# Splitting the third product of a graph layer: four blocks with A.T stationary and spans of 420 and 422 columns

## The chip, the cores and the metric

The kernel runs on one core of a Trainium2 chip. The metric is the device time of one execution in microseconds (us); the median of the runs is given. TensorE multiplies, ScalarE and VectorE prepare its operands and empty its accumulators, GpSimd does small work on single columns, and SyncE (SP) issues most of the transfers.

## The reference

The inputs are x (1354 x 512) and a symmetric, normalised adjacency matrix adj (1354 x 1354), both 32-bit floats.

```python
h = jnp.maximum(_layernorm(x, axis=-1), 0.0)
# inside the layer, with A = Coefficient2 = adj:
s = (A + A.T) * 0.5
s = s + jnp.eye(s.shape[0])
deg = jnp.sum(s, axis=1)
dinv = jnp.where(deg > 0, deg ** (-0.5), 0.0)
adj_n = dinv[:, None] * s * dinv[None, :]
y = Coefficient2 @ adj_n
y = y @ h
return x + y
```

The kernel computes it from the right. It forms g, which is h with its rows scaled by dinv (and by factors of 2 that cancel), then z = dinv * ((A + A.T + 2I) g), and at last x + A z. Both products have a matrix of 1354 x 1354 on one side and 512 columns on the other.

## The kernel before

The 1354 rows are cut into 11 row blocks of 128, the last with 74 rows. To keep the precision of 32-bit floats, each operand is held in two parts, a head (rounded to the format fp32r) and a rest (what the rounding left), and three products of parts are summed: head x head, head x rest and rest x head. For the last row block (k = FULL) two products are enough, since unused rows of its tiles carry the rest. So an output block takes 10 x 3 + 2 = 32 matmuls (32 pairs of a row block and two parts).

**Stages.** After some warming matmuls (L697), the first stage (`step` and `tail_step`, L644 to L670) makes the first 8 row blocks of z, one row block of the input after the other, as it is loaded and prepared. The second stage (`second`, L672) makes the last three row blocks of z from columns that were kept. The third stage (`third`, L681, called from L706 to L727) makes the result; its matmuls are all recorded at L690.

**The third stage.** The result has 1354 rows and 512 columns. `UPRIGHT` (384, from `upright = 3 * P` in `kernel`) of the rows are made upright, with a block of A.T as the stationary operand (128 columns of it, which are 128 rows of A) and all 512 columns of z moving: 3 output blocks (`UB`) of 128 x 512. The other 970 rows (`TURNED`) are made turned, with a block of z stationary (128 of its 512 columns) and a span of columns of A.T moving: 4 output blocks (`DB`) for each span. `GROUPS` names the order: a turned group of 512 columns (`PIECE`), the upright group, and a turned group of the 458 columns that are left. An output block lies in a PSUM bank of its own; groups 0 and 2 use banks 4 to 7, and group 1 banks 0 to 2 (`out_bank`, L198).

Within a group the loop runs over the 11 row blocks k, in them over the output blocks j, and in them over the pairs of parts. Only in the last group the last two row blocks (from `K_SPLIT` = 9) run inside j, so that an output block ends after the other and is added and sent while TensorE goes on.

**Pieces.** What comes from A.T in group and row block is a piece: ScalarE copies it into a ring as head (`head_piece`, L379, recorded at L382) and VectorE subtracts that to get the rest (`rest_piece`, L556, recorded at L560, or L516 for the last row block). The ring holds 9 pieces (`PIECES`). A piece waits until TensorE has finished the piece 9 before it (`wait_piece_free`, L202). The first 9 are made during the second stage, the others while the third runs, in one queue on each of the two engines. TensorE waits for the rest of a piece before each row block (L708).

**Results.** When the last row block of an output block is done, VectorE adds the residual x from SBUF (`results`, L574, recorded at L583) and SP sends the sum (L249 to L257). VectorE does it in its own queue, ahead of the rest of the piece that comes 9 row blocks later. The residuals are loaded by two transfers (L247 and L248) once the second stage is done, into memory that g held; VectorE waits for both before the tenth piece (L630). Turned results go out as out_t, with columns of the result as rows, upright ones as out_n.

The lines that set the groups, and the loop that runs them:

```python
UB = UPRIGHT // P
GROUPS = ((True, UPRIGHT, PIECE), (False, 0, UPRIGHT), (True, UPRIGHT + PIECE, TURNED - PIECE))
OUTPUTS = [DB if turned else UB for turned, _, _ in GROUPS]
...
if GROUPS[group][0]:
    stationary, moving = z[0:r, k, parts[0], j * P:(j + 1) * P], both[0:r, parts[1], 0:w]
else:
    stationary, moving = both[0:r, parts[0], j * P:(j + 1) * P], z[0:r, k, parts[1], :]
```

Of the kernel before, what the change touches and what calls it, by code (L numbers as in the profile page):

```python
# [4 lines left out]
P = 128  # L5


def graph_layer(nc: bass.Bass, x: bass.AP, A: bass.AP, AT_in: bass.AP, x_t: bass.AP, out_t: bass.AP, out_n: bass.AP):
# [20 lines left out]
    D, TURNED = out_t.shape  # L29
    UPRIGHT = out_n.shape[0]  # L30
# [13 lines left out]
    PIECE = 512  # L44
    PER_SLOT = 3
    UB = UPRIGHT // P
    GROUPS = ((True, UPRIGHT, PIECE), (False, 0, UPRIGHT), (True, UPRIGHT + PIECE, TURNED - PIECE))
    OUTPUTS = [DB if turned else UB for turned, _, _ in GROUPS]
    MADE = [sum(OUTPUTS[:k]) for k in range(len(GROUPS) + 1)]
    K_SPLIT = 9  # L50
# [18 lines left out]
    with ctx:  # L69
# [104 lines left out]
        PIECES = PER_SLOT * SLOTS  # L174
        NPIECES = len(GROUPS) * NB

# [12 lines left out]
        def piece(q):  # L189

            group, k = divmod(q, NB)
            _, c0, w = GROUPS[group]
            slot = (C_SECOND + q // PER_SLOT) % SLOTS
# [4 lines left out]
        def out_bank(group, j):  # L198
            turned, _, w = GROUPS[group]
            return bank[4 * ((group + 1) % 2) + j][:, 0:w if turned else D]  # L200
# [14 lines left out]
        def _(sp):  # L215
# [32 lines left out]
            sp.dma_start(x_res_n[:, :, :], x[0:UPRIGHT, :].rearrange("(b p) d -> p b d", p=P)).then_inc(res_done, 16)  # L248
            for group, (turned, c0, w) in enumerate(GROUPS):  # L249
                for j in range(OUTPUTS[group]):  # L250
# [507 lines left out]
```

## Time and profile before

| | before |
|---|---|
| median of 3 runs | 173.75 us (173.69 to 173.77) |
| the profiled execution | 173.72 us |
| its span, first to last instruction | 171.9 us |
| instructions | 2042 |
| matmuls and as many weight loads | 727, of which 352 in the third stage |
| third stage, first to last start of a matmul | 91.08 to 168.47 us |
| granted clock of TensorE over the span | 1.00 |

The profile is of one execution. "PE" is TensorE's matmuls and "PEld" its weight loads, which are recorded apart and overlap the matmuls. Matmuls overlap each other as well and their ends are modelled, so the spacing of starts tells what one costs, not its recorded length. "128*128 128x458" means a stationary operand of 128 rows and 128 columns and a moving one of 128 rows and 458 columns. Times in rows are us from the span's start; means and lengths of single instructions are in ns.

### The profile page before, as it was taken

What the parts mean: (1) busy time and instruction counts of PE and PEld (TensorE: products, weight loads), DVE (VectorE), ACT (ScalarE), POOL (GpSimd) and SP (SyncE); (2) the same over time, 40 slices, a digit from 0 to 9 for tenths busy, and PEclk for the clock granted to TensorE, in tenths of its full rate; (3) what the DMA queues carried; (4) which work ended last, traced back from release to release, by engine and by line L of the source; (5) the groups of instructions that cost most, each with busy time, mean ns of one, the idle gap of its engine ahead of it and who ended that gap; (6) DMA issues with size and microseconds to landing.
All of it is one profiled execution on the core that took longest, in us unless ns stands there. A gap on an engine that the chain in (4) does not pass through costs nothing.

```text
span 171.9 us, 2042 instructions
## 1 busy us (share of the span) xinstructions
PE 166.0 (97%) x727; PEld 136.1 (79%) x727; DVE 89.6 (52%) x190; ACT 76.6 (45%) x144; POOL 29.4 (17%) x55
## 2 busy tenths in 40 slices
PE   6799999999999999999999999999999999999992
PEld 5568888878888888876788888888888889999991
DVE  1598888888988879935145051214622337100022
ACT  2947888889888747813426121211233222100000
POOL 5122455554444620000000000000000000000000
PEclk9999999999999999999999999999999999999999
DMA  5999999999992000000014920000600004000014
GB/s 157 408 405 405 404 413 409 413 409 404 401 238 57 0 0 2 0 0 4 0 35 127 412 106 0 4 0 0 244 0 0 4 0 183 0 0 0 0 35 187
DMA packets 8567, 25.20 MB, mean 147 GB/s; under 512 B 899, under 2 KB 1923, under 8 KB 8557
## 3 DMA queue, kind: packets, MB, share of 16 engines
q1 hardware_dynamic: 8125, 24.38, 38.0%
q10 hardware_dynamic: 432, 0.69, 1.2%
q8 instruction: 6, 0.10, 0.3%
q14 instruction: 4, 0.03, 0.1%
HBM read 22.14 MB, written 2.77 MB: 145 GB/s over the span
## 4 chain that ended last, share of the span: by engine, by line
PE 76%; DVE 11%; issue 4%; POOL 3%; DMA 3%; SPq 0%; DVEq 0%; POOLq 0%
PE bank L690 45%; PE bank L642 31%; DVE S L457 4%; POOL power L296 3%; DMA AT<-in_adj_t_dram 3%; DVE S_hi L462 2%; DVE ring L512 1%; DVE g_scale L480 1%; DVE base L471 1%; DVE g L531 1%; DVE S L440 0%; DVE y_out L583 0%; DVE S_hi L449 0%; SPq L230 0%; DVE ring L503 0%
## 5 line engine op out<-in xcount | busy, mean ns | idle before, releaser
L642 PE MATMUL bank<-g,ring 128*128 128x512 f32 (+1 forms) x352 | 80.7, 391 | 0.3 <-DVE g L531 0.2
L642 PEld LDWEIGHTS bank<-g,ring 128*128 128x128 f32 (+1 forms) x352 | 64.5, 184 | 16.5 <-ACT ring L363 0.6
L690 PE MATMUL bank<-ring,z 128*128 128x512 f32 (+3 forms) x256 | 56.1, 380 | 0.0
L690 PEld LDWEIGHTS bank<-ring,z 128*128 128x128 f32 (+1 forms) x256 | 48.2, 188 | 7.7
L382 ACT CAST ring<-AT 128x512 fp32r<-128x512 f32 (+2 forms) x33 | 18.2, 570 | 41.0 <-PE bank L690 41.0
L560 DVE TENSOR_TENSOR ring<-AT,ring 128x512 fp32r<-128x512 f32 (+2 forms) x30 | 18.3, 624 | 32.1 <-ACT ring L382 25.9
L690 PE MATMUL bank<-z,ring 128*128 128x512 f32 x96 | 22.0, 390 | 0.0
L690 PEld LDWEIGHTS bank<-z,ring 128*128 128x128 f32 x96 | 18.0, 188 | 3.8
L296 POOL TENSOR_TENSOR power<-base,neg_half 128x2 f32<-128x2 f32 (+1 forms) x11 | 13.8, 1258 | 11.2 <-DVE base L471 11.2
L583 DVE TENSOR_TENSOR y_out<-bank,x_res 128x512 f32<-128x512 f32 (+1 forms) x8 | 5.0, 658 | 18.5 <-PE bank L690 18.5
L387 ACT ACTIVATE z<-bank,d_scale 128x512 fp32r<-128x512 f32 (+1 forms) x12 | 7.4, 695 | 13.9 <-PE bank L642 13.9
L457 DVE SCALAR_TENSOR_TENSOR S<-S,AT 128x1024 f32<-128x1024 f32 (+1 forms) x11 | 13.4, 1214 | 0.1
L363 ACT CAST ring<-S 128x1024 fp32r<-128x1024 f32 x10 | 10.5, 1048 | 3.6 <-DVE S L457 3.2
L512 DVE TENSOR_TENSOR ring<-S,ring 128x1024 fp32r<-128x1024 f32 x9 | 11.2, 1247 | 0.0
L370 ACT ACTIVATE g<-xr,g_scale 128x512 fp32r<-128x512 f32 (+2 forms) x11 | 7.7, 704 | 7.2 <-DVE g_scale L480 7.2
L570 DVE SCALAR_TENSOR_TENSOR z<-bank,d_scale,z 128x512 fp32r<-128x512 f32 x10 | 6.9, 742 | 6.9 <-ACT z L387 6.9
L292 POOL TENSOR_SCALAR base<-squares 128x1 f32<-128x1 f32 (+1 forms) x11 | 7.9, 715 | 14.8 <-ACT xr L347 14.8
L697 PE MATMUL bank<-g 128*128 128x512 f32 x23 | 7.7, 496 | 2.5 <-DVE g L585 1.5
L351 ACT ACTIVATE xr<-x_in,minus_mean 128x512 f32<-128x512 f32 (+1 forms) x12 | 8.7, 725 | 0.4
L697 PEld LDWEIGHTS bank<-g 128*128 128x128 f32 x23 | 5.4, 246 | 4.4 <-DVE g L585 1.5
L347 ACT ACTIVATE xr<-x_in,minus_mean 128x512 f32<-128x512 f32 (+1 forms) x12 | 8.6, 714 | 0.1
L339 ACT ACTIVATE xr<-x_in 128x512 f32<-128x512 f32 (+1 forms) x12 | 7.5, 626 | 0.9 <-DMA x_in<-in_x_dram 0.9
(59 smaller groups left out, 65.6 us busy)
## 6 DMA issues: line engine op xcount, KB each, us to landing
S<-in_adj_dram SPq DMA_DIRECT2D x9, 677.0 KB, 8.3
AT<-in_adj_t_dram SPq DMA_DIRECT2D x9, 677.0 KB, 9.5
x_in<-in_x_dram SPq DMA_DIRECT2D x11, 256.0 KB, 6.7
x_res<-in_x_t_dram SPq DMA_DIRECT2D x1, 1940.0 KB, 7.4
out_t_dram<-y_out SPq DMA_DIRECT2D x4, 256.0 KB, 2.3
out_t_dram<-y_out SPq DMA_DIRECT2D x4, 229.0 KB, 2.0
x_res_n<-in_x_dram SPq DMA_DIRECT2D x1, 768.0 KB, 8.9
out_n_dram<-y_out_n SPq DMA_DIRECT2D x3, 256.0 KB, 2.1
```

Source lines behind the costliest of these rows:

```text
L292: nc.gpsimd.tensor_scalar(base[0:r, b, 0:1], squares[0:r, b:b + 1], 1.0 / D, EPS, ALU.mult, ALU.add).then_inc(var_ready, 1)
L296: nc.gpsimd.tensor_tensor(power[0:r, b, :], base[0:r, b, :], neg_half[0:r, :], ALU.pow).then_inc(power_ready, 1)
L347: nc.scalar.activation(xr[0:r, b % XBUFS, :], x_in[0:r, b % XBUFS, :], ACT.Square, bias=minus_mean[0:r, b:b + 1], accum_out=squares[0:r, b ...
L351: nc.scalar.activation(xr[0:r, b % XBUFS, :], x_in[0:r, b % XBUFS, :], ACT.Relu, bias=minus_mean[0:r, b:b + 1]).then_inc(xr_ready, 1)
L363: nc.scalar.copy(ring[:, k % SLOTS, 0, 0:LOC], S[:, k % AROWS, 0:LOC]).then_inc(heads, 1)
L382: nc.scalar.copy(both[:, 0, 0:w], AT[:, k, c0:c0 + w]).then_inc(heads, 1)
L457: nc.vector.scalar_tensor_tensor(out=S[0:r, b % AROWS, 0:LOC], in0=S[0:r, b % AROWS, 0:LOC], scalar=1.0, in1=AT[0:r, b, 0:LOC], op0=ALU.mu ...
L512: nc.vector.tensor_tensor(ring[:, k % SLOTS, 1, 0:LOC], S[:, k % AROWS, 0:LOC], ring[:, k % SLOTS, 0, 0:LOC].bitcast(f32), ALU.subtract).t ...
L560: nc.vector.tensor_tensor(both[:, 1, 0:w], AT[:, k, c0:c0 + w], both[:, 0, 0:w].bitcast(f32), ALU.subtract).then_inc(rests, 1)
L642: return nc.tensor.matmul(dst, stationary, rhs[0:r, parts[1], :], start=first, stop=final)
L690: last = nc.tensor.matmul(out_bank(group, j), stationary, moving, start=k == 0 and parts == (0, 0), stop=k == FULL and parts == ways[-1])
L697: nc.tensor.matmul(bank[LO - 1][:, :], g[:, FULL, 0, 0:P], g[:, FULL, 0, :], start=True, stop=True)
```

## The change

The number of upright rows goes from 384 to 512, so that four blocks of A.T are stationary in the middle group, with all 512 columns of z moving. The 842 rows that are left are made turned, in two spans of nearly the same size, 420 and 422 columns, instead of 512 and 458. The middle group then has 4 output blocks (banks 0 to 3) and pieces of 512 columns instead of 384; the outer groups have 4 output blocks each as before, with shorter pieces. The order of groups, the ring, the loops and the waits keep their form; the counts in them follow from `GROUPS`. The residual loads and the outputs divide between out_t and out_n accordingly.

```diff
@@ -44,7 +44,8 @@
     PIECE = 512
     PER_SLOT = 3
     UB = UPRIGHT // P
-    GROUPS = ((True, UPRIGHT, PIECE), (False, 0, UPRIGHT), (True, UPRIGHT + PIECE, TURNED - PIECE))
+    HALF_TURNED = TURNED // 4 * 2
+    GROUPS = ((True, UPRIGHT, HALF_TURNED), (False, 0, UPRIGHT), (True, UPRIGHT + HALF_TURNED, TURNED - HALF_TURNED))
     OUTPUTS = [DB if turned else UB for turned, _, _ in GROUPS]
     MADE = [sum(OUTPUTS[:k]) for k in range(len(GROUPS) + 1)]
     K_SPLIT = 9
@@ -737,7 +738,7 @@
     adj = np.ascontiguousarray(adj)
     n = x.shape[0]
     full = n // P * P
-    upright = 3 * P
+    upright = 4 * P
     tail = n - full
```

## Rows read from the trace of the kernel before

**Rows 1.** The page's busy us, share of the span and instructions of each engine.
```profile
PE 166.0 (97%) x727; PEld 136.1 (79%) x727; DVE 89.6 (52%) x190; ACT 76.6 (45%) x144; POOL 29.4 (17%) x55
```
**Rows 2.** The chain that ended last, its last pieces: start us, us, what.
```profile
38.01 53.23 PE bank L642 x232
91.25 77.61 PE bank L690 x352
168.86 0.02 issue
168.88 0.63 DVE y_out L583
```
**Rows 3.** Timeline of TensorE's matmuls, third stage: start us, us, engine, line, operation.
```profile
91.08 29.25 PE L690 MATMUL bank<-ring,z 128*128 128x512 f32 x128
120.17 21.98 PE L690 MATMUL bank<-z,ring 128*128 128x512 f32 x96
142.00 26.85 PE L690 MATMUL bank<-ring,z 128*128 128x458 f32 x128
...
168.47 0.37 PE L690 MATMUL bank<-ring,z 94*128 94x458 f32 x1
```
**Rows 4.** Stretches of the groups: us; PE, PEld, DVE, ACT, POOL busy; clock; DMA.
```profile
91.00:119.90 28.90, 28.90 (x129) 23.90 (x128) 8.56 (x15) 7.60 (x14) 0.00 (x0) 1.00 0.27 97
120.20:141.70 21.50, 21.50 (x96) 17.81 (x95) 8.19 (x15) 6.17 (x11) 0.00 (x0) 1.00 0.13 50
142.00:168.40 26.40, 26.40 (x128) 23.87 (x127) 5.54 (x10) 1.73 (x3) 0.00 (x0) 1.00 0.11 41
```
**Rows 5.** Line 690, lengths in ns (min/median/max), windows 92:119 and 144:165.
```profile
L690 PE MATMUL bank<-ring,z x120: 389/389/399, 91.8 to 118.8; 128*128 128x512 f32 x119, 94*128 94x512 f32 x1
...
L690 PE MATMUL bank<-ring,z x103: 365/369/375, 143.7 to 164.9; 128*128 128x458 f32 x103
L690 PEld LDWEIGHTS bank<-ring,z x102: 187/188/191, 143.9 to 164.9; 128*128 128x128 f32 x102
```
**Rows 6.** Groups of matmuls by form: count, busy us, mean ns, idle before.
```profile
L690 PE MATMUL bank<-ring,z 128*128 128x512 f32 x124 | 28.8, 389 | 0.0
L690 PE MATMUL bank<-ring,z 128*128 128x458 f32 x124 | 26.5, 370 | 0.0
```
**Rows 7.** Groups of ACT and DVE by form, from 90 us on.
```profile
L382 ACT CAST ring<-AT 128x512 fp32r<-128x512 f32 x5 | 2.9, 620 | 2.6 <-PE bank L690 2.6
...
L560 DVE TENSOR_TENSOR ring<-AT,ring 128x512 fp32r<-128x512 f32 x4 | 2.6, 686 | 6.2 <-DMA x_res_n<-in_x_dram 6.2
L583 DVE TENSOR_TENSOR y_out<-bank,x_res 128x458 f32<-128x458 f32 x4 | 2.5, 635 | 18.5 <-PE bank L690 18.5
L583 DVE TENSOR_TENSOR y_out<-bank,x_res 128x512 f32<-128x512 f32 x4 | 2.5, 682 | 0.0
L583 DVE TENSOR_TENSOR y_out_n<-bank,x_res_n 128x512 f32<-128x512 f32 x3 | 1.9, 681 | 0.0
```
**Rows 8.** Transfers: GB/s in 40 slices; issues with KB each, us to landing.
```profile
GB/s 157 408 405 405 404 413 409 413 409 404 401 238 57 0 0 2 0 0 4 0 35 127 412 106 0 4 0 0 244 0 0 4 0 183 0 0 0 0 35 187
...
x_res<-in_x_t_dram SPq DMA_DIRECT2D x1, 1940.0 KB, 7.4
out_t_dram<-y_out SPq DMA_DIRECT2D x4, 229.0 KB, 2.0
x_res_n<-in_x_dram SPq DMA_DIRECT2D x1, 768.0 KB, 8.9
```
**Rows 9.** Waits (total us, times, longest), and VectorE's timeline at 100.7 us.
```profile
ACT ring L382 <- PE bank L690: 41.0, 24, 2.2
DVE ring L560 <- ACT ring L382: 25.9, 17, 2.2
...
100.72 0.69 DVE L560 TENSOR_TENSOR ring<-AT,ring 128x512 fp32r<-128x512 f32 x1 [6.16 <-DMA x_res_n<-in_x_dram]
```
**Rows 10.** Timeline of single weight loads (PEld) and one matmul near 10 us.
```profile
9.40 0.19 PEld L697 LDWEIGHTS bank<-g 128*128 128x128 f32 x1
9.57 0.39 PE L697 MATMUL bank<-g 128*128 128x512 f32 x1
10.31 0.19 PEld L642 LDWEIGHTS bank<-g,ring 128*128 128x128 f32 x1 [0.55 <-issue]
10.42 0.19 PEld L642 LDWEIGHTS bank<-g,ring 128*128 128x128 f32 x1
```

## The prediction
> **What bounds the kernel now.** I read the busy shares first [rows 1]: TensorE's matmuls fill 97% of the span, every other engine at most 52%, and its weight loads 79%. The share alone doesn't say that TensorE sets the end, so the chain of waits followed back from the end came next [rows 2]: its last 133.5 us of 171.9 are two unbroken pieces of TensorE, one of them line 690, the third stage, with 352 matmuls in 77.61 us, and after it one VectorE addition. No wait on another engine stands inside that piece. So in the stage that the change touches, time is the number of matmuls times the spacing of their starts, and only this spacing has to be predicted.
>
> The spacing comes from the timeline of line 690 [rows 3]. The first group (512 moving columns) starts at 91.08, the middle one (A.T stationary, 512 columns of z moving) at 120.17, the last (458 columns) at 142.00, and the stage's last matmul starts at 168.47.
> - First group: 29.09 us / 128 = 0.2273 us.
> - Middle group: 21.83 us / 96 = 0.2274 us. Which operand stands still makes no difference.
> - Last group: 26.47 us / 127 intervals = 0.2084 us.
>
> The recorded length of a matmul (389 or 370 ns) is of no use here, because matmuls overlap: 352 of them at 0.38 us would be 134 us, not 77.
>
> The granted clock is 1.00 in all three groups [rows 4], TensorE's upper level of 2.4 GHz, one moving column in 0.417 ns. So 512 columns stream for 0.2133 us and 458 for 0.1908 us, and what is left over for each matmul is 0.0140 us at 512 and 0.0176 us at 458. I call that the rest. The whole prediction is a statement on the rest at 420 and 422 columns, which the trace doesn't contain.
>
> **The change, part by part.**
>
> *Columns.* Before, each pair of row block k and parts streams 4 x 512 + 3 x 512 + 4 x 458 = 5416 columns; after, 4 x 420 + 4 x 512 + 4 x 422 = 5416. A block of 128 rows moved from "z stationary" to "A.T stationary" costs one matmul of 512 columns and saves four of 128. Streaming changes by nothing.
>
> *Matmuls.* Each row block but the last has three pairs of parts and the last has two, so each output block takes 32 matmuls. Eleven output blocks (352) become twelve (384). The change adds 32 matmuls with their weight loads, each worth one rest, and cuts 256 matmuls to a length not measured before, so that their rest may differ.
>
> *The rest at 421 columns (the mean).* Bound from below: the 0.0140 of the 512-column rows, if the rest is a constant. Bound from above, if the growth from 0.0140 to 0.0176 goes on: the spacing falls by (0.2274 - 0.2084) / 54 = 0.352 ns a column, which gives 0.2084 - 37 x 0.000352 = 0.1954 us at 421, a rest of 0.0200. I take 0.0176, that of the nearest row: 458 is 37 columns away, 512 is 91. A second reason: the 458-column matmuls have recorded lengths that vary between 365 and 375 ns all through an undisturbed stretch, where the median of the 512-column ones equals their minimum of 389 [rows 5]. The 512-column stream falls into a regular beat and this one doesn't, so 512 looks like the special case and 458 like an ordinary short span. Spacing after: 421 x 0.417 ns = 0.1754, plus 0.0176, is 0.1930 us.
>
> *Sum of the stage.* From first to last start it takes 77.39 us now (168.47 - 91.08). After: 128 x 0.2274 + 255 x 0.1930 = 29.11 + 49.22 = 78.33 us, so 0.94 us more.
>
> *A rule against this sum.* The rows show a rest of 14.0 and 17.6 ns [rows 3]. The Trainium skill, "TensorE: Matmul & The Clock Gate", section "Back-to-back issue gap", gives the isolated warm spacing as columns / 2.4 plus 2.5 ns. By it 32 more matmuls would cost 32 x 2.5 = 0.08 us and shorter spans nothing; the rows have five to seven times that rest.
>
> *The end.* Now 3.43 us lie between the last matmul's start and the end of the span. With 422 columns for 458 the last matmul's recorded length shrinks by 36 x (389 - 370) / 54 = 0.013 us [rows 6]; the last addition by 36 x (682 - 635) / 54 = 0.031 us [rows 7]; the last transfer carries 211 KB for 229 KB, and 18 KB at the 187 GB/s of the profile's last slice would be 0.10 us [rows 8]. Most of a transfer's 2.0 us is not bytes, so I take half, 0.05, between 0 and 0.10. Together 0.09 us less.
>
> *The makers of the pieces.* ScalarE copies and VectorE subtracts each piece of A.T. In the outer groups a row block now lasts 12 x 0.193 = 2.32 us instead of 2.73 or 2.50; in the middle group, whose pieces grow from 384 to 512 columns, 12 x 0.2274 = 2.73 instead of 9 x 0.2274 = 2.05. A 512-column piece costs 0.62 us on ScalarE and 0.69 on VectorE [rows 7], far below 2.3, and today these engines wait 41.0 and 25.9 us for a buffer and for each other [rows 9]. Nothing on the path. If that cover were gone, TensorE would stand for one copy and one subtraction, 1.3 us, for each late piece.
>
> *Loads and queues.* VectorE holds back the tenth piece until both residual loads are in, at 100.72 us [rows 9]. TensorE needs that piece nine row blocks into the stage: at 91.08 + 9 x 2.73 = 115.6 now, at 91.08 + 9 x 2.32 = 112.0 after. The two loads move together what they did (1940 + 768 KB become 1684 + 1024 KB), so 11 us of slack stay. SP's queue gets one more output transfer, in the middle of the stage, and VectorE a fourth addition of 0.68 us there [rows 7], ahead of the last group's ninth piece, which TensorE wants 8 x 2.32 = 18.5 us later. The change adds no wait and moves none. In the second stage, the copies of the first nine pieces get shorter on ScalarE and VectorE, which TensorE doesn't wait for there [rows 2]. All of this: zero.
>
> *Sum.* The profiled execution took 173.72 us, of which 171.9 are the span. 173.72 + 0.94 - 0.09 = 174.57. The median of the runs shown lies 0.03 us above that execution, so I predict 174.6 us.
>
> **The rivals.**
>
> *The rest is a constant (not slower).* If the 3.6 ns of extra rest belong to 458 itself (it is no multiple of 4, and 420 is; but 422 isn't), all outer matmuls have 0.0140. Then 29.11 + 255 x 0.1894 = 77.41, which is 0.02 more than now; with the end, 0.07 less: 173.7 us. The extra 32 matmuls are then paid for by the 128 matmuls of 458 columns that lose their extra rest. It decides up to a rest of about 0.0157. The equal spacing of both 512-column groups speaks for a constant; the last group's 0.2084 speaks against it. If 420 goes this way and 422 stays as 458 is, the rest is 0.0158 on average and the time about 174.15. The Trainium skill's rule above is a variant of this rival with a smaller constant, and would also end within 0.1 us of today.
>
> *The rest goes on growing.* With 0.1954 us for each outer matmul: 29.11 + 49.83 = 78.94, 1.55 more, less 0.09: 175.2 us. For it: the only two lengths in the trace lie on that line. Against it: two points make any line, and I know no work that grows when a span gets shorter.
>
> *Weight loads set a floor.* A load is recorded with 188 ns [rows 5], and 420 columns stream for 175. If 458 columns were already held up by loading, the spacing would stay at 0.2084 however short the span: 29.11 + 53.14 = 82.25, 4.86 more: 178.5 us. For it: in the last group a load, recorded with 188 ns, leaves only 20 ns of every 208 free. Against it [rows 10]: where TensorE stood idle, the second load began 0.11 us after the first (10.31 and 10.42), although each is recorded with 0.19 us, so a load occupies its path for 0.11. And a load that came late (9.40) let its matmul start at 9.57, 0.17 later, before the load's recorded end. A floor of 0.11 to 0.17 lies below 0.193. The Trainium skill, on the page named above, section "LDWEIGHTS (loading the stationary operand)", gives columns / 1.2, which is 107 ns for 128 columns; the 0.11 agrees.
>
> *The pieces come late.* Worked out above: 11 us of slack, and a price of 1.3 us a piece if I am wrong, for instance 175.9 us for one piece on top of the forecast. Next to nothing in the profile speaks for it.
>
> **How the numbers follow.** What a measurement of this kernel can tell from no change is about 0.2%, or 0.35 us: 173.4 to 174.1 is "same". Chances: the forecast (rest 0.016 to 0.019) 55%, constant rest 18%, growing rest 17%, floor of the weight loads 5%, late pieces 1%, a rest still smaller than at 512 columns 4%. The last is the only way to faster, and it would have to be under 0.0128 us. Of the forecast's 55% I count 3 to "same", because its lower edge lies at 174.15. So faster 0.04, same 0.21, slower 0.75. The range takes in the constant rest below (173.7, and a little under it) and the growing rest above (175.2), and leaves out the floor: 173.5 to 175.4.
>
> **What the profile after would show.** Right: three unbroken stretches of line 690 with 128 matmuls each, the middle one 29.1 us long and the outer ones about 24.7 each, at a granted clock of 1.00; no idle time of TensorE before any of them; the last matmul starting about 78.3 us after the stage's first; the weight loads at an unchanged 188 ns with hardly 5 ns between them; ScalarE's and VectorE's waits on TensorE still tens of us. Outer stretches of 24.2 us would show the constant rest, of 25.0 the growing one, of 26.7 the floor. The prediction is wrong in its ground, not only in a size, if TensorE shows idle time on a piece in the third stage, if the middle group's spacing leaves 0.227, or if the stage starts at another time than 91.1 us, since nothing ahead of it is touched on the path.

## The result and the profile after

| | before | after |
|---|---|---|
| median | 173.77 us (173.69 to 174.00, 5 runs) | 174.38 us (174.16 to 174.79, 5 runs) |
| ratio, 95% interval | | 1.0033 [1.0023, 1.0044] |
| profiled execution / its span | 173.72 / 171.9 us | 174.16 / 172.3 us |

The changed kernel is slower by 0.61 us, a third of a per cent. 174.6 us had been predicted, with 173.5 to 175.4 as the range. Its profiled execution is the fastest of its five, so the two profiled executions lie only 0.44 us apart. The lines below are one further down than in the kernel before (691 for 690), since the change adds a line.

The page of the changed kernel, busy us and share of the span, to set beside [rows 1]:
```profile
PE 166.6 (97%) x759; PEld 142.0 (82%) x759; DVE 89.4 (52%) x191; ACT 76.6 (44%) x144; POOL 29.4 (17%) x55
```
Its chain that ended last, the last pieces (start us, us, what), beside [rows 2]:
```profile
37.84 53.24 PE bank L643 x232
91.07 78.32 PE bank L691 x384
169.39 0.02 issue
169.41 0.60 DVE y_out L584
```
The form is the same, two unbroken pieces of TensorE and one addition. The first piece has its length to 0.01 us (53.24 against 53.23); the second grew from 77.61 to 78.32. Beside that only the addition is shorter, by 0.03.

The timeline of TensorE in the third stage, beside [rows 3]; the last row is the stage's last matmul:
```profile
90.91 24.67 PE L691 MATMUL bank<-ring,z 128*128 128x420 f32 x128
115.42 29.25 PE L691 MATMUL bank<-z,ring 128*128 128x512 f32 x128
144.51 24.87 PE L691 MATMUL bank<-ring,z 128*128 128x422 f32 x128
...
169.02 0.36 PE L691 MATMUL bank<-ring,z 94*128 94x422 f32 x1
```
Start to start: 24.51 us / 128 = 0.1915 at 420 columns, 29.09 / 128 = 0.2273 in the middle group as before, 24.51 / 127 = 0.1930 at 422. From first to last start it is 78.11 us, against 77.39: 0.72 more. From the last start to the end of the span it is 3.3 us against 3.4: 0.1 less. That makes 0.6, which is the difference of the medians. The profiled executions are 0.17 nearer, because this one's third stage began at 90.91 instead of 91.08. That is scatter of the loading stage: in the executions of kernels that don't differ before the third stage the start lies anywhere from 90.86 to 91.36.

Stretches of the three groups (as in [rows 4]) and the waits of the engines that make the pieces (as in [rows 9]):
```profile
91.00:115.30 24.30, 24.30 (x129) 23.88 (x128) 8.60 (x14) 8.06 (x14) 0.00 (x0) 1.00 0.32 115
115.50:144.40 28.90, 28.90 (x129) 23.90 (x128) 9.12 (x16) 6.24 (x11) 0.00 (x0) 1.00 0.08 30
144.60:169.00 24.40, 24.40 (x128) 23.75 (x127) 5.31 (x10) 1.64 (x3) 0.00 (x0) 1.00 0.14 53
```
```profile
ACT ring L383 <- PE bank L691: 42.8, 24, 2.2
DVE ring L561 <- ACT ring L383: 26.3, 15, 2.1
```
TensorE is busy through each stretch at a granted clock of 1.00, and its weight loads fill nearly all of the outer ones (23.88 of 24.30 us). The makers of the pieces wait as much as before.

### The profile page after: what moved, and what is told of

Read it like the earlier page. It is cut to its first block, busy times and chain, and to the rows that moved or that the text cites. A ratio compares the mean times of both kernels' runs of the same rounds, so it can differ in the third digit from the quotient of the medians.

```text
span 172.3 us, 2108 instructions
## 1 busy us (share of the span) xinstructions
PE 166.6 (97%) x759; PEld 142.0 (82%) x759; DVE 89.4 (52%) x191; ACT 76.6 (44%) x144; POOL 29.4 (17%) x55
## 4 chain that ended last, share of the span: by engine, by line
PE 76%; DVE 11%; issue 4%; POOL 3%; DMA 3%; SPq 0%; DVEq 0%; POOLq 0%
PE bank L691 45%; PE bank L643 31%; DVE S L458 4%; POOL power L297 3%; DMA AT<-in_adj_t_dram 3%; DVE S_hi L463 2%; DVE ring L513 1%; DVE g_scale L481 1%; DVE base L472 1%; DVE g L532 1%; DVE S L441 0%; DVE y_out L584 0%; DVE S_hi L450 0%; SPq L231 0%; DVE ring L504 0%
## 5 line engine op out<-in xcount | busy, mean ns | idle before, releaser
L691 PE MATMUL bank<-ring,z 128*128 128x420 f32 (+3 forms) x256 | 49.5, 354 | 0.0
L383 ACT CAST ring<-AT 128x420 fp32r<-128x420 f32 (+2 forms) x33 | 18.2, 570 | 42.8 <-PE bank L691 42.8
L561 DVE TENSOR_TENSOR ring<-AT,ring 128x420 fp32r<-128x420 f32 (+2 forms) x30 | 18.1, 624 | 33.3 <-ACT ring L383 26.3
L691 PE MATMUL bank<-z,ring 128*128 128x512 f32 (+1 forms) x128 | 29.3, 390 | 0.0
L691 PEld LDWEIGHTS bank<-z,ring 128*128 128x128 f32 (+1 forms) x128 | 24.0, 188 | 5.0
L297 POOL TENSOR_TENSOR power<-base,neg_half 128x2 f32<-128x2 f32 (+1 forms) x11 | 13.8, 1258 | 11.2 <-DVE base L472 11.2
L584 DVE TENSOR_TENSOR y_out<-bank,x_res 128x420 f32<-128x420 f32 (+1 forms) x8 | 4.5, 592 | 17.1 <-PE bank L691 17.1
L513 DVE TENSOR_TENSOR ring<-S,ring 128x1024 fp32r<-128x1024 f32 x9 | 11.2, 1246 | 0.0
```

The costliest lines, as they stand in the source:

```text
L297: nc.gpsimd.tensor_tensor(power[0:r, b, :], base[0:r, b, :], neg_half[0:r, :], ALU.pow).then_inc(power_ready, 1)
L383: nc.scalar.copy(both[:, 0, 0:w], AT[:, k, c0:c0 + w]).then_inc(heads, 1)
L513: nc.vector.tensor_tensor(ring[:, k % SLOTS, 1, 0:LOC], S[:, k % AROWS, 0:LOC], ring[:, k % SLOTS, 0, 0:LOC].bitcast(f32), ALU.subtract).t ...
L561: nc.vector.tensor_tensor(both[:, 1, 0:w], AT[:, k, c0:c0 + w], both[:, 0, 0:w].bitcast(f32), ALU.subtract).then_inc(rests, 1)
L691: last = nc.tensor.matmul(out_bank(group, j), stationary, moving, start=k == 0 and parts == (0, 0), stop=k == FULL and parts == ways[-1])
```

## The experiments

Two questions were open: whether the added matmuls or the shorter spans cost the 0.7 us, and what the rest (what a matmul's spacing has beyond its columns at 0.417 ns) depends on. In the tables "stage" is the time from the first to the last matmul start of the third stage in the one profiled execution, and "spacing" is taken from the starts in the trace. Each ratio is to executions of the kernel before that belong to the same set of runs; their medians lie between 173.72 and 173.81 us. Code is shown in part; "..." stands for lines left out.

**Each half of the change alone.** `s1_512_330` takes the four upright blocks and leaves `GROUPS` as it was, so that the spans are 512 and 330:

```diff
-    upright = 3 * P
+    upright = 4 * P
```

> One part of the change alone: four blocks of A.T stationary, so 384 matmuls, but the spans stay unbalanced, 512 and 330 columns. Constant rest of 14 ns: first to last start 128 x 0.2274 x 2 + 127 x 0.1515 = 77.5 us, as before (77.4), and about 0.2 us less at the end: 173.6 us. Short-span theory (17 ns at 330, 14 at 512): 77.8 us, 174.0 us, so 0.4 us faster than the changed kernel, since only 128 matmuls have the larger rest. Growing rest (spacing 0.163 us at 330): 78.9 us, about 175.1. Weight-load floor at 0.17 us: 79.8 us, about 176.0.

`s2_484_486` keeps three upright blocks and 352 matmuls, and balances the spans. What its expectation calls the staircase theory, a spacing of its own for each width, comes from the width runs told of below:

```diff
-    GROUPS = ((True, UPRIGHT, PIECE), (False, 0, UPRIGHT), (True, UPRIGHT + PIECE, TURNED - PIECE))
+    FIRST = 484
+    GROUPS = ((True, UPRIGHT, FIRST), (False, 0, UPRIGHT), (True, UPRIGHT + FIRST, TURNED - FIRST))
```

> The other part of the change alone: three blocks of A.T stationary and 352 matmuls as in the kernel before, but the 970 turned columns balanced, 484 and 486 instead of 512 and 458. If the added matmuls were what costs, this would cost nothing: 173.75. Staircase theory: 218.8 ns at 484 and about 219.3 at 486: 21.8 + 128 x 0.2188 + 127 x 0.2193 = 77.7 us, 0.3 more than before, and with the longer last span 0.1 more at the end: 174.15. With a constant rest of 14 ns for both: 21.8 + 128 x 0.2157 + 127 x 0.2165 = 76.9, 173.4 us.

| | matmuls | spans | stage | median | ratio to before |
|---|---|---|---|---|---|
| before | 352 | 512, 458 | 77.39 us | | 1 |
| after | 384 | 420, 422 | 78.11 | 174.38 | 1.0033 [1.0023, 1.0044] |
| s1_512_330 | 384 | 512, 330 | 77.63 | 173.62 | 0.9991 [0.9983, 1.0000] |
| s2_484_486 | 352 | 484, 486 | 77.82 | 174.36 | 1.0030 [1.0021, 1.0039] |

The timelines of the third stage, `s1_512_330` first and then `s2_484_486`:
```profile
91.36 29.25 PE L690 MATMUL bank<-ring,z 128*128 128x512 f32 x128
120.45 29.25 PE L690 MATMUL bank<-z,ring 128*128 128x512 f32 x128
149.54 19.77 PE L690 MATMUL bank<-ring,z 128*128 128x330 f32 x128
```
```profile
91.33 28.20 PE L691 MATMUL bank<-ring,z 128*128 128x484 f32 x128
119.37 21.98 PE L691 MATMUL bank<-z,ring 128*128 128x512 f32 x96
141.19 28.33 PE L691 MATMUL bank<-ring,z 128*128 128x486 f32 x128
```
With all 32 added matmuls the first kernel isn't slower than before; without one of them the second is as slow as the whole change. In the stage alone each half costs something, 0.24 us the first and 0.43 the second, of the 0.72 of the whole. The first gets its cost back at the end, which is 0.35 us shorter with a last span of 330 columns (3.09 us after the last start, against 3.44); the second has an end 0.06 longer. So added matmuls needn't cost time, and nearly equal spans did; the split of 436 and 406 below shows that this hangs on the widths and not on their being nearly equal. The first kernel's 173.62 us is what a constant rest had given (173.6), but its stage lies between the 77.5 of that theory and the 77.8 of the short spans. In `s1_512_330` the 512-column matmuls keep 227 ns, and 330 columns take 153.3 ns in the settled stretch, a rest of 15.8. In `s2_484_486` a 512-column span is given up, and 484 and 486 columns take 28.04 us / 128 = 0.219 and 0.220 us, a rest of 17 to 18 ns. Its stage stands 0.1 us above the 77.7 expected from the rests of the width runs; a constant rest of 14 ns, which would have made it faster than before, is out.

**The rest by width.** Two kernels stream in every row block another number of columns, which a table `WIDTHS` gives (parts of the result are left out; each ran once):

```diff
+                    v, m = WIDTHS[group][k], STILL[group][k]
                     if GROUPS[group][0]:
-                        stationary, moving = z[0:r, k, parts[0], j * P:(j + 1) * P], both[0:r, parts[1], 0:w]
+                        stationary, moving = z[0:r, k, parts[0], j * P:j * P + m], both[0:r, parts[1], 0:v]
...
```

> The kernel before, in whose third stage each row block streams only the first part of its columns, a different width for each row block: 512 to 460 in the first group, 512 to 454 of z in the middle group, 458 to 416 in the last. So columns of the result are left out, and its time is not to be compared; only the spacing of the 12 (middle group 9) matmuls of each row block is read. Short-span theory (the rest beside the streaming is about 17 ns for any width below 512, and 512 with 14 ns is a special case): spacing = width x 0.417 + 17, so 217 ns at 480, 204 at 448, 190 at 416. Divisibility theory (what counts is whether the width is a multiple of some power of two): 13 to 14 ns at 480, 448 and 416, as at 512, and 16 to 18 ns at widths such as 458, 462, 506. Growing theory (the rest grows as the width falls, by 0.065 ns a column): 16 ns at 480, 18 at 448, 20 at 416, smoothly.

> As the run with widths near 512, with shorter ones: 512, then 384 to 128 in the first group, 512 and then 436 to 272 of z in the middle group, 458 and then 422 to 344 in the last; columns of the result are left out. Short-span theory: 17 ns of rest at every width until weight loads take over. Divisibility theory: 13 to 14 ns at 384, 352, 320, 288 and 256. Growing theory: the spacing would be 137 ns at 256, a rest of 30 ns. Weight-load floor: from rows of the kernel before, a load holds its path for 0.11 to 0.17 us, so the spacing should stop falling somewhere between those two: below a width of about 230 if the floor is 0.11, below about 370 if it is 0.17.

Mean spacing of the matmuls within a row block, the first two intervals left out, and the rest, in ns:

| columns | ns | rest | | columns | ns | rest |
|---|---|---|---|---|---|---|
| 512 | 227.1 | 13.8 | | 408 | 184.3 | 14.3 |
| 500 | 226.7 | 18.3 | | 400 | 180.0 | 13.3 |
| 480 | 216.6 | 16.6 | | 384 | 176.3 | 16.3 |
| 464 | 208.9 | 15.6 | | 352 | 160.9 | 14.2 |
| 458 | 207.6 | 16.7 | | 320 | 146.0 | 12.7 |
| 448 | 206.7 | 20.0 | | 304 | 137.8 | 11.2 |
| 444 | 200.1 | 15.1 | | 256 | 119.7 | 13.0 |
| 436 | 193.3 | 11.7 | | 224 | 111.3 | 18.0 |
| 424 | 193.3 | 16.7 | | 192 | 111.8 | 31.8 |
| 416 | 188.6 | 15.2 | | 128 | 111.7 | 58.3 |

Down to 256 columns the rest jumps between 10 and 20 ns from one width to the next. What trend it has goes against the growing rest: over all widths of these two runs and the third one below, its mean is 17 ns from 440 to 510 columns, 15 from 350 to 440 and 13 from 256 to 350. So the growing rest falls (it wanted 30 at 256, the trace has 13). So does divisibility: 480 and 448 have 16.6 and 20.0, not 13 to 14. So does my own reading that 512 is special and all other spans have 17. The steps can be read in single rows of `w1_near`, the timeline of TensorE at the first matmul of two row blocks; from the first to the second, 12 matmuls of 448 columns lie in between:
```profile
145.04 0.37 PE L695 MATMUL bank<-ring,z 128*128 128x448 f32 x1
147.52 0.37 PE L695 MATMUL bank<-ring,z 128*128 128x444 f32 x1
```
2.48 us / 12 = 0.207 for 448 columns, the same as for 458.

Below 256 the spacing stops. Three weight loads in a row of `w2_short`, where 128 columns move (the timeline of the loads):
```profile
107.20 0.19 PEld L695 LDWEIGHTS bank<-ring,z 128*128 128x128 f32 x1
107.31 0.19 PEld L695 LDWEIGHTS bank<-ring,z 128*128 128x128 f32 x1
107.42 0.19 PEld L695 LDWEIGHTS bank<-ring,z 128*128 128x128 f32 x1
```
One load each 0.11 us, though each is recorded with 0.19. This is the floor of the pair of load and matmul, 111.7 ns in the mean, which the prediction had put between 0.11 and 0.17 from [rows 10].

**Whether the rest is the weight load.** `w3_still` changes the number of stationary columns (`STILL`, in the slices shown above) and of contraction rows (`DEEP`) instead (parts of the result are left out; it ran once):

```diff
-                    r = MIX if parts == (1, 1) else P
+                    r = MIX if parts == (1, 1) else DEEP[group][k]
```

> The kernel before, in whose third stage each row block has a different number of stationary columns (first group: 128 to 32 with 512 moving; last group: 128 to 32 with 458 and with 420 moving) or of rows (middle group: 128 to 32 of the contraction). Rows and columns of the result are left out, only spacings are read. If the rest is a matter of the weight load, it should shrink with fewer stationary columns, from 14 ns at 128 columns to a few ns at 32 (512 moving). If it is a matter of the moving stream alone, spacing stays at 227 ns for every stationary size and every number of rows.

With 512 columns moving the spacing is 227.2 ns at 128 stationary columns and more, not less, with fewer: 233.3 at 120 and 112, 229.9 at 96, 230.1 at 64, 231.8 at 32. With 420 moving it is 191.1, 191.2, 191.8 and 190.8 at 128, 96, 64 and 32; with 458 it is 207.6, 209.4, 203.0 and 209.7. The first matmuls of its row blocks with 120 and 112 stationary columns, 12 matmuls apart:
```profile
93.72 0.40 PE L695 MATMUL bank<-ring,z 128*120 128x512 f32 x1
96.52 0.40 PE L695 MATMUL bank<-ring,z 128*112 128x512 f32 x1
```
2.80 us / 12 = 0.233. These are stretches of 12, each after another shape, but the second stage has 32 matmuls in a row with 74 stationary columns, and they too are 233 ns apart (7.47 us / 32). A shorter load doesn't shrink the rest. The stream alone isn't all either, or 512 columns would have kept 227 ns. Fewer rows alone, from 120 down to 94 in the middle group, change little: each row block is back at 227 ns after five slower intervals (228 to 236).

**The width runs as a guide to the split.** If widths have spacings of their own, shifting the cut by eight columns should move the time.

> The changed kernel with its 842 turned columns cut into 436 and 406 instead of 420 and 422; same number of matmuls (384), same columns. Staircase theory (the spacing isn't a constant beside the streaming; each width has a step of its own, as the width runs showed: 193.3 ns at 436, 182.2 at 404 and 184.3 at 408): 128 x 0.1933 + 127 x 0.1832 + 29.1 = 77.1 us from first to last start, 0.3 less than the kernel before, and 0.2 less at the end: 173.3 us. Constant theory (about 16 ns of rest for every short span; the scatter over widths comes from the shortness of the stretches of 12 matmuls): as the changed kernel, 174.4 us.

> The same cut at 428 and 414, eight columns from the split of 436 and 406. Staircase theory: 198.8 ns at 428 and about 190 at 414, 128 x 0.1988 + 127 x 0.190 + 29.1 = 78.7 us, 1.3 more than the kernel before, less 0.2 at the end: 174.9 us. Constant theory: 174.4 us.

436 and 406 columns came to 173.71 us, ratio 0.9997 [0.9988, 1.0006], with a stage of 77.68; 428 and 414 to 174.18 us, 1.0027 [1.0017, 1.0036], with 77.94. These two and the changed kernel have the same number of matmuls and of columns. The first is clear of the changed kernel, so the constant theory (174.4 for all) falls; the second's interval overlaps that of the changed kernel. Neither number was hit: 173.3 and 174.9 had been expected. In the first, 436 columns took 197.8 ns in its full row blocks and not 193.3; in the second, 428 took 196.0 and not 198.8, and 414 took 187.0 and not 190.

**One width, two beats.** The next run of widths has some of them twice.

> Another run of widths, one for each row block, columns of the result left out: 436, 434, 438, 442, 430, 428, 426, 414, 406 of A.T in the first group, 414 to 340 of z in the middle one, 436, 406, 344, 340, 304, 272, 398, 402 of A.T in the last. Staircase theory: flat steps at whole multiples of 6.67 ns (the time of 16 columns), 193.3 ns for 426 to 436 where a stretch finds its beat and more where it does not, 153.3 for 336 to 346; the same spacing for one width in each group, whichever operand moves. If the steps were an accident of place or operand, one width would have different spacings in different groups (436, 406, 398, 402, 414 and 428 stand twice).

First matmuls of row blocks in its timeline; the 12 matmuls of 436 columns lie between the first row and the second, and again between the third and the fourth:
```profile
93.62 0.36 PE L695 MATMUL bank<-ring,z 128*128 128x436 f32 x1
95.94 0.35 PE L695 MATMUL bank<-ring,z 128*128 128x434 f32 x1
...
136.81 0.36 PE L695 MATMUL bank<-ring,z 128*128 128x436 f32 x1
139.19 0.34 PE L695 MATMUL bank<-ring,z 128*128 128x406 f32 x1
```
2.32 us / 12 = 0.193 and 2.38 / 12 = 0.198, in one kernel, with operands of the same kind. 344 had 153.3 ns in the last group of `w2_short` and 157.8 here. 406, 414, 398 and 402 agree within 1 ns. So some widths showed one spacing and others two. Between the two stretches of 436 two things differ: the place in the ring, and what ran before, a settled stretch of 512 columns in one case, of 458 in the other. In `s436_406` the second stage runs before, and its last matmul has only 94 rows.

`s436_lead` puts eight settled matmuls of 512 columns in between:

```diff
...
             final = len(GROUPS) - 1
+            for _ in range(8):
+                nc.tensor.matmul(bank[3][:, :], z[:, 0, 0, 0:P], z[:, 0, 0, :], start=True, stop=True)
             for group in range(len(GROUPS)):
```

> The split of 436 and 406 with eight more matmuls of 512 columns ahead of the third stage, into a bank that nothing reads: they cost 8 x 0.227 = 1.8 us by themselves. One width, 436, has had two beats: 193.3 ns in two width runs, where it followed a settled stretch of 512 columns, and 197.8 ns in another, where it followed 458, and in the kernel with the split, where it followed the short-contraction matmuls at the end of the second stage. If what runs before a stretch decides its beat, the first group settles at 193.3 here: 128 x 0.1933 = 24.75 us instead of 25.34, and the time is 173.71 + 1.8 - 0.6 = 174.9. If the place or the operands decide, it stays at 25.34 us: 175.5.

The timelines of TensorE, `s436_406` and then `s436_lead`:
```profile
91.15 25.50 PE L691 MATMUL bank<-ring,z 128*128 128x436 f32 x128
116.49 29.25 PE L691 MATMUL bank<-z,ring 128*128 128x512 f32 x128
145.58 23.59 PE L691 MATMUL bank<-ring,z 128*128 128x406 f32 x128
```
```profile
90.92 2.00 PE L708 MATMUL bank<-z 128*128 128x512 f32 x8
92.76 24.96 PE L691 MATMUL bank<-ring,z 128*128 128x436 f32 x128
117.56 29.30 PE L691 MATMUL bank<-z,ring 128*128 128x512 f32 x128
146.70 23.59 PE L691 MATMUL bank<-ring,z 128*128 128x406 f32 x128
```
The first group falls from 25.34 to 24.80 us, at 193.3 ns through its ten full row blocks; only the last row block, in which full and 94-row matmuls alternate, is at 200. The place is that of `s436_406`, so it isn't the place: eight matmuls decided the beat of the 128 after them. The time, 175.29 us (1.0082 [1.0068, 1.0095]), pays 1.84 us for them and lies 0.4 above the 174.9 expected; the stage, 77.19, gave what was wanted.

**The same without added work.** It is enough to multiply the short row block of the second stage first, so that the stage ends in full matmuls:

```diff
-                for k in range(NB):
+                for k in (FULL, *range(FULL)):
...
-                                       k == 0 and parts == (0, 0), k == FULL and parts == ways[-1])
+                                       k == FULL and parts == (0, 0), k == FULL - 1 and parts == ways[-1])
```

> The split of 436 and 406, and in the second stage the short last row block (k = FULL) is multiplied first instead of last, so that the stage ends in full matmuls of 512 columns at their settled 227 ns, with no added matmul. If what runs before a stretch decides its beat, the first group keeps 193.3 ns through: 24.8 us instead of 25.34, first to last start 77.15, and the time is 173.71 - 0.54 = 173.2 us, below the kernel before. If it took the added matmuls themselves, 25.34 us and 173.7.

> The changed kernel with the same order in the second stage (short last row block first). Its first group, 420 columns, had 191.1 ns in the changed kernel and in one width run, and 192.9 in another. If 420 has a faster beat that a settled stretch of 512 columns leads into, as 436 has, the group falls from 24.5 to some 24.0 us (187 to 188 ns) and the time from 174.4 to 173.9; if 191.1 is its beat whatever comes before, the group stays at 24.5 us and the time at 174.3 to 174.4.

The timelines, `s436_tailfirst` and then `s420_tailfirst`:
```profile
91.05 24.96 PE L691 MATMUL bank<-ring,z 128*128 128x436 f32 x128
115.85 29.30 PE L691 MATMUL bank<-z,ring 128*128 128x512 f32 x128
144.99 23.59 PE L691 MATMUL bank<-ring,z 128*128 128x406 f32 x128
```
```profile
91.43 24.12 PE L691 MATMUL bank<-ring,z 128*128 128x420 f32 x128
115.39 29.25 PE L691 MATMUL bank<-z,ring 128*128 128x512 f32 x128
144.48 24.87 PE L691 MATMUL bank<-ring,z 128*128 128x422 f32 x128
```
Lengths of the first group's matmuls in ns (min/median/max), `s436_406` and then `s436_tailfirst`; the first are in a pattern of several values, the second in a steady beat:
```profile
L691 PE MATMUL bank<-ring,z x123: 356/361/367, 91.7 to 115.9; 128*128 128x436 f32 x120, 94*128 94x436 f32 x3
L691 PE MATMUL bank<-ring,z x120: 355/355/367, 91.8 to 114.8; 128*128 128x436 f32 x118, 94*128 94x436 f32 x2
```
436 columns: 24.80 us instead of 25.34, stage 77.19, and 173.41 us, 0.9986 [0.9977, 0.9994], the one kernel here whose interval lies wholly below 1, though 0.30 us below `s436_406` where 0.54 had been expected. 420 columns, the changed kernel's own first group: 115.39 - 91.43 = 23.96 us instead of 24.51, or 186.7 ns instead of 191.1 in the full row blocks, and 173.90 us, 1.0009 [1.0000, 1.0017]. The slow beat of this group was most of what the change cost: 0.48 of 0.61 us went with it. The new order isn't quite free. The second stage's 96 matmuls take 22.07 us from start to start in both kernels and 22.02 in all others, which shows in the chain as well (`s436_406`, then `s436_tailfirst`):
```profile
38.07 53.24 PE bank L643 x232
37.92 53.29 PE bank L643 x232
```

**The end of the span.** `s330_512` is `s1_512_330` with the spans in the other order.

> Four blocks of A.T stationary, with the short span first: 330 and then 512 instead of 512 and then 330. The stage should be as long as with the other order, 77.6 us from first to last start, if a width has its own spacing in either place. The end is the difference: after the last matmul's start 3.09 us remained with 330 columns last, 3.44 with 458 and 3.50 with 486, so about 3.56 with 512. That gives 173.62 + 0.47 = 174.1 us. If the end were not a matter of the last span, it stays at 173.6.

It took 174.06 us, 1.0013 [1.0004, 1.0022], as expected, with a stage of 77.61, and 3.57 us from the last matmul's start to the end. Over the kernels this end is 3.09 us with 330 columns last, 3.29 with 406, 3.33 with 422, 3.44 with 458, 3.50 with 486 and 3.57 with 512, about 2.7 ns a column.

## Why the prediction was right, and where it wasn't

*The bound and the method* held: no wait entered the third stage, the middle group kept 0.2273, and the difference is the added matmuls, the spacing in the outer groups and the end. (One reading was off: the two pieces of TensorE and the addition in [rows 2] fill 131.5 us, not 133.5; nothing was worked out from it.) One stated sign was too strict: I had said that another start of the stage than 91.1 would speak against the ground of the prediction; it was 90.91, which is scatter.

*The rest at 421 columns.* Predicted 0.0176 us, measured 0.0168 (the mean of 0.1915 and 0.1930, less 0.1754). This is the only mis-sized term: 255 x 0.0008 = 0.2 us, and it is why the stage grew by 0.72 and not 0.94. The end came out as predicted (0.1 against 0.09), and the loads, the makers, the extra output and the longer middle pieces cost nothing, as predicted.

*The reason given for the rest* was wrong, and that the number came near was luck. 458 isn't an ordinary span that stands for the others, and nearness in width was no ground: 448, ten columns from it, has 20.0 ns, and 436, fifteen columns from 421, has 11.7 or 16. What I used as a second reason (the lengths of 458 vary, those of 512 don't) did point to something real: some stretches run in a steady beat, others in a pattern of several values. But I took it for a property of the width, and it also depends on the matmuls before, a term that the prediction didn't have. With 420 columns the changed kernel had a pattern of 189, 191 and 194 ns; after a settled stretch of 512 it has a steady 186.7, a rest of 11.7, below anything the trace of before shows. My lower bound for the rest, 0.0140, was therefore no bound. Had the second stage ended on full matmuls, the change would have cost 0.1 us, hardly to be told from nothing ([1.0000, 1.0017]): the forecast would have been 0.7 us too high, with the same reasons for it.

*The split into causes.* I booked the cost as 32 more matmuls at one rest each, plus a change of the rest. In the stage this booking holds: 32 x 0.0139 = 0.45 us for the added matmuls, 128 x (0.0165 - 0.0139) = 0.33 for the first group, 127 x (0.0172 - 0.0177) = -0.06 for the last, together 0.72. The two half changes show what the booking didn't say. The added matmuls with a last span of 330 columns cost only 0.24 us in the stage, since 330 has a rest 2 ns below that of 458, and win 0.35 at the end. Balancing alone costs 0.43 in the stage, because it gives up 128 matmuls at the 13.9 ns of 512 for ones at 17.4.

*The rivals.* The constant rest (173.7) and the growing rest (175.2) were both off for this kernel, and the width runs reject both as rules. The floor of the weight loads exists, at 111.7 ns, far below 0.193; the argument from [rows 10] was right. The Trainium skill, "TensorE: Matmul & The Clock Gate", section "LDWEIGHTS (loading the stationary operand)", gives a load as columns / 1.2, so 107 ns for 128 columns; the trace agrees to within 5 ns. The Trainium skill, on the same page, section "Back-to-back issue gap", gives the spacing of isolated matmuls as columns / 2.4 plus 2.5 ns. That is not what these streams with a load before each matmul show: 10 to 20 ns stand where it has 2.5. Late pieces did not occur.

*What stays open.* Why a stretch settles on one beat or another, and what in the matmuls before decides it: the 94-row matmul led 436 and 420 into the slow beat, but so did full matmuls of 458 columns with 436, and 512 columns settle at 226.7 after the 94-row matmul all the same. Many steady ones are whole multiples of 6.67 ns, the time of 16 columns: 226.7 at 512, 206.7 at 448, 193.3 at 436, 186.7 at 420, 180.0 at 400, 153.3 at 330. The patterns in between (208 at 458, 191 at 420, 198 at 436) aren't, and no run shows what inside TensorE makes them. It wasn't tried whether the last groups could be led into a better beat. The faster first group of `s436_tailfirst` took 0.49 us off the stage, and the new order put 0.05 on the second stage; the medians, each against the kernel before in its own set, gained 0.36 (0.01 us below it and 0.37). What is left of the 0.54 expected lies within the intervals, about 0.15 us to each side.

## What to carry to other kernels

Where TensorE is never idle, cost a new tiling by the start-to-start spacing of its matmuls, and measure that spacing for each width that will run, in the surroundings in which it will run: between 256 and 512 columns the part that isn't streaming was 10 to 20 ns, smaller in the mean for narrower spans but with jumps between neighbours, and which of these it was counted as much as 32 matmuls more or less. What runs just before a long stretch, here one matmul of 94 rows, can leave that whole stretch in a slower beat; putting such matmuls first in their sum instead of last cost 0.05 us and was worth half a microsecond in 25, for 436 and for 420 columns. Stretches of 512 columns came back to their 226.7 ns after such a matmul too. Equal spans are no aim in themselves: a full span of 512 and a short one last (173.62 us) was better than 420 and 422 (174.38), in part because the end of the kernel shrinks with the last span, while 436 and 406 came to 173.71.

## What the runs showed of the hardware that I had not expected

- A stretch of 128 matmuls of one width ran in its full row blocks at 193.3 or at 197.8 ns (436 columns), and at 186.7 or 191.1 (420), by what had run in the few matmuls before, with the granted clock at 1.00 in each. The groups of 512 columns, which all follow a 94-row matmul, came back to 226.7 ns in every kernel.
- A row block of 128 moving columns takes as long as one of 192: 111.7 and 111.8 ns for each pair of load and matmul.
- The clock fell after matmuls with few contraction rows. In `w3_still` TensorE ran 18 matmuls with 64 and then 32 rows, with no idle time in the profile (at the changes to 64, to 32 and back to 128 rows two intervals between starts were 0.32 to 0.34 us, the others 0.22 to 0.24), and after them seven of the next eleven intervals between starts were 427 ns. Its stretches (columns as in [rows 4]), with the granted clock at 1.00 and 1.00, then 0.59 in the mean, then 1.00 again; at 427 ns for 512 columns TensorE is at its lower level, 1.2 GHz. It is one execution, and no run tells whether the few rows were the reason:
```profile
135.00:137.40 2.40, 2.40 (x11) 1.58 (x9) 0.64 (x1) 0.58 (x1) 0.00 (x0) 1.00 0.03 7
137.50:139.70 2.20, 2.20 (x10) 1.56 (x9) 0.64 (x1) 0.57 (x1) 0.00 (x0) 1.00 0.00 0
139.80:143.50 3.70, 3.70 (x11) 2.93 (x11) 0.64 (x1) 0.60 (x2) 0.00 (x0) 0.59 0.00 0
145.00:147.00 2.00, 2.00 (x11) 1.82 (x10) 2.00 (x4) 0.57 (x1) 0.00 (x0) 1.00 0.41 154
```
